# Value pieces of the QKV projection split straight from PSUM, the high half by ScalarE and the low half by VectorE

### Which function is being tuned?

```python
# layer 0
xn = group_norm(x, norm_w, norm_b)                       # 32 groups
qkv = jnp.einsum('oc,bchw->bohw', qkv_w, xn).reshape(B, 3 * C, T) + qkv_b[None, :, None]
qkv = qkv.reshape(B * heads, 3 * ch, T)
q, k, v = jnp.split(qkv, 3, axis=1)
w = jnp.einsum('bct,bcs->bts', q * scale, k * scale)
w = jax.nn.softmax(w.astype(jnp.float32), axis=-1)
h = jnp.einsum('bts,bcs->bct', w, v).reshape(B, C, H, W)
x = x + jnp.einsum('oc,bchw->bohw', proj_w, h) + proj_b[None, :, None, None]
# layer 1
hn = group_norm(x, gn_gamma, gn_beta)
q, k, v = conv1x1(hn, q_w, q_b), conv1x1(hn, k_w, k_b), conv1x1(hn, v_w, v_b)
attn = jax.nn.softmax(jnp.einsum('bci,bcj->bij', q, k) * scale, axis=-1)
x = x + conv1x1(jnp.einsum('bcj,bij->bci', v, attn), proj_w, proj_b)
```

### What does the change do?

Value pieces no longer pass through the staging buffers. ACT writes their high half from PSUM to its place with the scale applied, in the slot of the piece. DVE makes the low half a slot later in one operation, PSUM times the scale minus the high half, ahead of the z high halves of that slot. The PSUM bank is freed by DVE's operation instead of by ACT's copy, and the second product waits for DVE's semaphore where it waited for POOL's. Query, key, g and u pieces stay as they were.

```diff
--- before.py
+++ after.py
@@ -171,11 +171,17 @@
 PIECE_NO = {piece: i for i, piece in enumerate(PIECES)}
 
 
+def is_direct(piece):
+
+    return piece[0] == "qkv" and piece[3] >= 4
+
+
 def numbers(*kinds):
     return {piece: i for i, piece in enumerate(piece for piece in PIECES if piece[0] in kinds)}
 
 
-STAGE_NO = numbers("qkv", "g", "u")
+DIRECT_NO = {piece: i for i, piece in enumerate(piece for piece in PIECES if is_direct(piece))}
+STAGE_NO = {piece: i for i, piece in enumerate(piece for piece in PIECES if piece[0] in ("qkv", "g", "u") and not is_direct(piece))}
 RESID_NO = numbers("proj")
 EVAC_NO = numbers("pv0", "nm1", "pv1", "gn")
 PV0_NO = numbers("pv0")
@@ -569,6 +575,7 @@
         turned = [sem(f"turned_{i}") for i in range(BOTH_SLOTS)]
 
         piece_done, staged, evacuated = sem("piece_done"), sem("staged"), sem("evacuated")
+        direct_hi, direct_lo = sem("direct_hi"), sem("direct_lo")
         stg_hi, split_done = sem("stg_hi"), sem("split_done")
         proj_scaled, resid_done = sem("proj_scaled"), sem("resid_done")
         nrm_copied, att_lo = sem("nrm_copied"), sem("att_lo")
@@ -736,6 +743,8 @@
                         before = PIECES[PIECE_NO[piece] - 2]
                         if before in STAGE_NO:
                             pe.wait_ge(staged, STAGE_NO[before] + 1)
+                        elif before in DIRECT_NO:
+                            pe.wait_ge(direct_lo, DIRECT_NO[before] + 1)
                         elif before in RESID_NO:
                             pe.wait_ge(resid_done, RESID_NO[before] + 1)
                         else:
@@ -788,7 +797,7 @@
                     places, order = tile_slots(b * UNITS0 // 4 + q)
                     lowest, step = min(places), abs(places[1] - places[0])
                     if q % QUARTERS == 0:
-                        pe.wait_ge(split_done, STAGE_NO[("qkv", b, p, 5)] + 1)
+                        pe.wait_ge(direct_lo, DIRECT_NO[("qkv", b, p, 5)] + 1)
                     pe.wait_ge(inv_done, INV_NO[(0, b, 2 * q + 1)] + 1)
                     bank_free(piece)
                     out = bank(piece)
@@ -944,6 +953,10 @@
                     nc.scalar.activation(bank(piece), bank(piece), ACT.Identity, scale=out_scale[:, 0:1],
                                          bias=b_out0[:, piece[3]:piece[3] + 1]).then_inc(proj_scaled, 1)
 
+                def direct_his(piece):
+                    act.wait_ge(piece_done, PIECE_NO[piece] + 1)
+                    nc.scalar.activation(split_home(piece, 0), bank(piece), ACT.Copy, scale=QSC).then_inc(direct_hi, 1)
+
                 def normalise(layer, b, chunks):
                     for i in chunks:
                         n, c, half = z_rows(layer, b, i), i % CT, i // CT
@@ -969,6 +982,8 @@
                     for piece in PIECES_AT[(b, s)]:
                         if piece in STAGE_NO:
                             stage(piece)
+                        if piece in DIRECT_NO:
+                            direct_his(piece)
                         if piece in RESID_NO:
                             scale_proj(piece)
 
@@ -1009,6 +1024,11 @@
                     if n >= 2:
                         dve.wait_ge(att_lo, n - 1)
                     v.tensor_tensor(pvs0[:, n % 2, :], out[:, 0:2 * P], nrm, ALU.mult).then_inc(evacuated, 1)
+
+                def direct_los(piece):
+                    dve.wait_ge(direct_hi, DIRECT_NO[piece] + 1)
+                    v.scalar_tensor_tensor(split_home(piece, 1), bank(piece), QSC, split_home(piece, 0), ALU.mult,
+                                           ALU.subtract).then_inc(direct_lo, 1)
 
                 def norms_of_nm1(piece):
                     dve.wait_ge(piece_done, PIECE_NO[piece] + 1)
@@ -1100,6 +1120,8 @@
                     for piece in PIECES_AT.get(earlier(b, s, 1), ()):
                         if piece in RESID_NO:
                             residual0(piece)
+                        if piece in DIRECT_NO:
+                            direct_los(piece)
                     if has_l1(b):
                         z_his(1, b - 1, Z1_AT.get(s - 1, ()))
                     if has_next(b):
```

### What did one profiled run look like?

How to read it: one execution, slowest core, us unless ns; L and a number is a source line. 1 busy time by engine, 2 the same in 40 slices (tenths; PEclk the granted TensorE clock), 3 DMA queues, 4 the chain that set the end, 5 groups by cost and what they waited for, 6 DMA issues and landing times.

```text
span 2955.8 us, 61604 instructions
## 1 busy us (share of the span) xinstructions
PE 2670.0 (90%) x25344; PEld 1678.9 (57%) x25344; DVE 1435.6 (49%) x2976; ACT 1818.0 (62%) x2576; POOL 1861.4 (63%) x1300
## 2 busy tenths in 40 slices
PE   8477699998999999998999989999999989999698
PEld 5345454665556655566546655566546655567346
DVE  4255454446634555346544465345544466345403
ACT  1286677457765767556775577656774577656431
POOL 0277768557775668657684678656695577755431
PEclk7599899999999999999999999999999999999799
DMA  5189897679866887778976797768876788568513
GB/s 189 57 155 203 156 180 150 136 144 190 158 143 142 171 163 155 143 146 172 167 143 151 146 175 147 155 143 166 178 152 136 142 189 158 122 127 149 107 29 72
DMA packets 1332376, 436.50 MB, mean 148 GB/s; under 512 B 1252608, under 2 KB 1301888, under 8 KB 1328640
## 3 DMA queue, kind: packets, MB, share of 16 engines
q1 hardware_dynamic: 1332096, 432.56, 73.3%
HBM read 107.40 MB, written 23.07 MB: 44 GB/s over the span
## 4 chain that ended last, share of the span: by engine, by line
PE 68%; POOL 11%; ACT 5%; DVE 5%; issue 4%; DMA 3%; POOLq 0%; ACTq 0%; DVEq 0%; SPq 0%
PE work L729 37%; PE work L805 11%; PE scores L729 10%; PE scores L758 8%; POOL probs_hl L1144 6%; DMA probs_t<-probs_hl 3%; PE work L780 3%; ACT probs L910 2%; DVE small L982 2%; POOL x_z L1180 1%; POOL nat L1149 1%; ACT probs_hl L920 1%; ACT staging L936 1%; POOL att_u L1149 1%; POOL att_u L1155 1%
## 5 line engine op out<-in xcount | busy, mean ns | idle before, releaser
L1144 POOL TENSOR_TENSOR probs_hl<-probs,probs_hl 128x1024 f16<-128x1024 f32 x576 | 1231.5, 2146 | 160.9 <-ACT probs_hl L920 160.2
L982 DVE TENSOR_REDUCE small<-scores 128x1 f32<-128x1024 f32 x576 | 701.0, 1217 | 764.8 <-PE scores L758 422.8
L910 ACT ACTIVATE probs<-scores,small 128x1024 f32<-128x1024 f32 x576 | 687.8, 1194 | 619.6 <-DVE small L987 616.4
L920 ACT ACTIVATE probs_hl<-probs 128x1024 f16<-128x1024 f32 x576 | 603.3, 1047 | 36.1 <-DMA probs_t<-probs_hl 30.1
L758 PE MATMUL scores<-nat 64*128 64x512 f16 x3072 | 382.1, 382 | 78.0 <-ACT probs L910 75.2
L1155 POOL TENSOR_TENSOR att_u<-pv_staging,att_u 128x256 f16<-128x256 f32 (+1 forms) x171 | 91.9, 548 | 559.2 <-DVE pv_staging L1011 559.1
L805 PE MATMUL work<-probs_t,nat 128*64 128x256 f16 x6144 | 377.3, 282 | 46.0 <-DMA probs_t<-probs_hl 46.0
L729 PE MATMUL work<-probs_t,att_u 128*128 128x128 f16 x6144 | 373.5, 225 | 50.2 <-ACT staging L936 27.0
L729 PEld LDWEIGHTS work<-probs_t,att_u 128*128 128x128 f16 x6144 | 366.5, 101 | 54.9 <-ACT staging L936 30.3
L805 PEld LDWEIGHTS work<-probs_t,nat 128*64 128x64 f16 x6144 | 353.8, 114 | 50.5 <-issue 49.4
L729 PE MATMUL work<-z,wqkv_pair 128*128 128x512 f16 x1536 | 354.3, 383 | 12.8 <-issue 9.9
(11 more groups left out here) (111 smaller groups left out, 2368.5 us busy)
## 6 DMA issues: line engine op xcount, KB each, us to landing
wide<-w_wide SPq DMA_DIRECT2D x24, 1024.0 KB, 5.9
xin_g<-x SPq DMA_DIRECT2D x16, 1024.0 KB, 6.6
wqkv_pair<-w_pairs SPq DMA_DIRECT2D x32, 512.0 KB, 4.8
x_z<-x SPq DMA_DIRECT2D x16, 1024.0 KB, 6.1
y<-x_z SPq DMA_DIRECT2D x32, 512.0 KB, 3.7
z_staging<-x SPq DMA_DIRECT2D x56, 256.0 KB, 3.7
probs_t<-probs_hl SPq DMA_TRANSPOSE x576, 4.6
wqkv_pair<-w_pairs SPq DMA_DIRECT2D x32, 256.0 KB, 4.0
```

What stands on the lines that cost most here:

```text
L910: nc.scalar.activation(probs32[k % P32_SLOTS], scores[:, k % BANKS0, :, :].rearrange("p a t -> p (a t)"), ACT.Exp, bias=exp_bias[:, k % BA ...
L920: nc.scalar.activation(probs_hi[k % BOTH_SLOTS], probs32[k % P32_SLOTS], ACT.Copy).then_inc(hi_done, 1)
L982: v.tensor_reduce(neg_max[:, k % BANKS0:k % BANKS0 + 1], scores[:, k % BANKS0, :, :], AX.XY, ALU.max, negate=True).then_inc(neg_max_done, 1)
L1144: g.tensor_tensor(probs_lo[k % BOTH_SLOTS], probs32[k % P32_SLOTS], probs_hi[k % BOTH_SLOTS], ALU.subtract).then_inc(lo_done, 1)
```

### How long did it take before?

| | before |
|---|---|
| median of 3 runs | 2956.54 us (2954.27 to 2957.44) |
| profiled execution, its own time | 2957.58 us |
| profiled execution, span of the trace | 2955.8 us |
| PE busy | 2670.0 us, 90% |
| POOL busy | 1861.4 us, 63% |
| ACT busy | 1818.0 us, 62% |
| DVE busy | 1435.6 us, 49% |
| granted TensorE clock, mean | 0.952 |
| chain that ended last, shares | PE 68%, POOL 11%, ACT 5%, DVE 5%, issue 4%, DMA 3% |

### What did the forecast say?

TensorE, busy 90% of the span, was taken to bound the kernel. Gains of 3 to 10 us around z1 and perhaps 1 to 3 us elsewhere summed to about 8 us off 2956.5: 2949 us, range 2937 to 2960.

### Faster or slower?

Change in run time: +0.49%.

| | before | after |
|---|---|---|
| median | 2953.38 us (8 runs, 2945.42 to 2959.68) | 2966.94 us (8 runs, 2961.79 to 2977.49) |
| ratio of the two | | 1.0049, 95% interval 1.0029 to 1.0069 |
| profiled execution, its own time | 2957.58 us | 2962.02 us |
| PE busy | 2670.0 us | 2656.6 us |
| ACT busy | 1818.0 us | 1780.5 us |

What follows compares the result with a forecast made beforehand.

Steps and rivals of the forecast that it cites:

- Bank reuse costs nothing: PSUM banks of value pieces: the piece two after one always stands two slots on or more, so cost nothing.
- VectorE has room: VectorE: one added operation of 512 columns per value piece, estimated 0.75 us, 48 us in all, engine busy half the time.
- The gain: 3 to 10 us around z1 and 1 to 3 us elsewhere: TensorE's waits: 0.4 to 1 us a batch before the first g piece, up to 0.5 behind; elsewhere, exponentials holding up scores.
- this step moves only by 0.63 us: GpSimd around z1: with the first subtraction gone, the next low half still awaits ScalarE's copy, gaining only ScalarE's 0.63 us.
- The strongest way to the other side: VectorE blocks on slot 16's high half, delaying z1's high halves 1 to 2 us; about 2964 us; slower by over 0.2%: 0.12.

### Why was the prediction wrong?

The forecast was 2949 us, 8 us under the 2956.5 us then known. Measured was 2966.9 us against 2953.4 us, 13.6 us slower. The main cause is the place of VectorE's new operation, behind the row maximum of its slot: with the same operation moved ahead of the maximum in five of the eight slots of a batch that have one, the kernel took 2956.7 us, ratio 1.0013 instead of 1.0049.

- **"Bank reuse costs nothing: the piece two after a value piece always stands two slots on or more." The count is right, the conclusion wrong, and it is half of the main cause.** The change hands the freeing of the PSUM bank from ScalarE to VectorE, and puts the operation behind the row maximum of the next slot. VectorE works in order. Where the next unit is one of layer 1, that maximum waits for 5.34 us of score matmuls, while VectorE is idle for 4.25 us and the finished piece lies in its bank. TensorE then waits 0.35 us for it and starts its second product 0.51 us late, in slots 37 and 53 of every batch: 7.2 us in the profiled pair. I counted slots as if they were equal lengths of time and did not ask what stands ahead of the operation in VectorE's queue. Moving the low half ahead of the maximum in the two slots before these alone took these steps away and gave a ratio of 1.0022 (1.0008 to 1.0035).
- **VectorE has room, being busy half the time. Wrong for where the operation stood, and the other half.** Behind the maximum its 0.68 us pushes back the next maximum and bias (scores in slot 42 start 0.51 us late) and VectorE's evacuations (slot 59, 0.77 us late): 7.7 us. Moving it ahead in the other three slots alone (4, 39 and 55) took 6.7 of these away and gave 1.0029 (1.0015 to 1.0043). With all five slots moved VectorE's load is what it was, and the kernel is 10.2 us faster. So the place of the operation, not its 44 us, is what cost 10 of the 13.6 us.
- **The gain: 3 to 10 us around z1 and 1 to 3 us elsewhere. There was none.** TensorE's wait for z1 did fall, by 2.8 us in all, but because TensorE came to it later: 5.8 us had been lost one piece earlier, in slot 17. From the start of the value piece in slot 16 to that of the first g piece the changed kernel takes 0.39 to 0.48 us longer in every batch, 2.9 us in all, where 0.4 to 1 us a batch less had been forecast. In the changed kernel's profile the g pieces themselves ran 9.7 us shorter; that is TensorE's granted clock in that execution, and was not so in another execution with the same work there. With VectorE's low half left out the kernel took 2951.6 us, ratio 1.0004 (0.9988 to 1.0020), and z1 was still 1.7 us late: the relief of 76 and 38 us is worth nothing that can be measured.
- **"The next low half needed ScalarE's copy that ended at 1476.88 us, so this step moves only by 0.63 us." A misreading, and it is why the gain failed.** GpSimd makes the low half of a unit's probabilities two slots behind the unit, ScalarE its high half one slot behind. The copy that ended at 1476.88 belongs to the next unit. The low half that started then needed the copy before it, which ended at 1473.34; it waited only for GpSimd, busy with the small subtraction of the value piece (1.35 us there). With that subtraction gone it moved up into its place: it started 0.9 us behind the start of TensorE's value piece of slot 16 before, and 0.4 us ahead of it after. There it meets VectorE's casts of z1: where a GpSimd operation runs when a cast begins, the cast ends 0.28 us after that operation does. One batch, in the kernel before and then in the changed one:

```profile
1475.26 1.94 DVE L1062 CAST x_z<-z_staging 128x512 f16<-128x512 f32 x2 [0.91 <-ACT z_staging L957]
...
1476.88 2.31 POOL L1144 TENSOR_TENSOR probs_hl<-probs,probs_hl 128x1024 f16<-128x1024 f32 x1
```

```profile
1472.45 4.41 POOL L1166 TENSOR_TENSOR probs_hl<-probs,probs_hl 128x1024 f16<-128x1024 f32 x2
...
1473.56 3.58 DVE L1082 CAST x_z<-z_staging 128x512 f16<-128x512 f32 x2 [0.24 <-ACT z_staging L970]
...
1478.41 2.75 PE L736 MATMUL work<-z,wqkv_pair 128*128 128x512 f16 x12 [0.59 <-DVE pv_staging L1026]
```

Two casts that take 0.42 us each alone fill 3.58 us, and end with GpSimd's pair of operations (1476.86) plus 0.28 us. In the kernel before the two took 1.94 us and ended with the small subtraction (1476.92) plus 0.28 us. Behind them the second product of slot 16 waits for its evacuation, and TensorE waits 0.59 us for that bank. This stands in the trace, and in that of the kernel without the low half alike. A kernel that frees the casts from it was not found; but with an operation in the casts' place that takes longer (25 us more over all of them) the kernel before lost in the same two places, 2.7 us at slot 17 and 7.4 us in all up to the first g piece, and its ratio went to 1.0050.
- **The strongest way to the other side** was named: VectorE in order, 1 us a batch, 2964 us. It had the right engine and nearly the right time, the time by luck. The row maxima it mentioned do slip (slot 42). But it set the loss at z1's high halves behind slot 16; there the whole loss is 2.9 us, of which 1.7 stay without the low half. The loss came in slots 37, 42, 53 and 59, and half of it through the held bank, which it left out. Its weight, 0.12, was too low for an operation put into an in-order queue behind a wait for another engine.

What stays open is the last 0.0013 with the low half first (0.9999 to 1.0028): by the times it cannot be told from nothing, though the trace has z1's 2.9 us in it.

### What carries over to other kernels?

When an operation also frees a buffer, price it by what stands ahead of it in its engine's queue, not by its engine's busy share: put it ahead of the first wait that is for something later than its own input. Idle time of an engine is only of use to what stands before the instruction it idles for. And before work is taken from GpSimd, look at what moves up into its place and which VectorE operation waits for that; which operation an input belongs to is read from the program's order, not from two times that happen to meet. And a gain in one profile has to be looked for in a second one, with TensorE's granted clock beside it: here it stood behind 7.2 us that looked like a gain of the change.

### What did the runs show of the hardware?

A VectorE cast from SBUF to SBUF (512 columns, float32 to float16) took 0.41 to 0.43 us when no GpSimd operation ran at its start. With a GpSimd operation running at its start, as in 111 of 128 casts before and 104 of 128 after, it took up to 2.36 us, and its end lay 0.28 us behind the end of that operation (5th to 95th percentile 0.28 to 0.30 us). Part of it in the changed kernel, VectorE and then GpSimd:

```profile
1686.79 0.42 DVE L1082 CAST z<-z_staging 128x512 f16<-128x512 f32 x1
...
1688.51 2.31 DVE L1082 CAST z<-z_staging 128x512 f16<-128x512 f32 x1
```

```profile
1687.29 1.16 POOL L1202 TENSOR_TENSOR z<-z_staging,z 128x512 f16<-128x512 f32 x1 [2.31 <-DVE z L1082]
1688.40 2.13 POOL L1166 TENSOR_TENSOR probs_hl<-probs,probs_hl 128x1024 f16<-128x1024 f32 x1
```

The two-input form with both inputs in SBUF took 0.68 us alone and ended 0.55 us after GpSimd's operation. The low half, with one input in PSUM, never took more than 0.693 us whatever GpSimd did, nor did the batch statistics of 512 columns from SBUF (674 ns median, 695 at most). So it is not VectorE as a whole that waits.

The Trainium skill, page "SBUF — State Buffer", section "Who interferes with whom", says that VectorE and GpSimd share one pair of SBUF ports under an exclusive lock, that a copy or cast in a 2-port mode and any VectorE instruction with two SBUF inputs (against a GpSimd operation that reads SBUF) take it, and that the loser is blocked for the whole instruction. The traces agree in all the forms above: the cast and the two-input form from SBUF wait, the one with a PSUM input and the one-input statistics do not.
